# Issuing the stores of the rotated query and key rows from ScalarE in the first stage of an attention-plus-MLP block

## What was changed

The loop over the tiles e leaves the sync engine's program. ACT issues the same stores, to the same places and with the same semaphores, in a new helper, `store_rows`. Inside slot e the pair of tile e-3 is issued after `e32` of tile e and ahead of `e_hi` of tile e-1. The pairs of tiles 5, 6 and 7 are issued at the group's end, the first ahead of the last `e_hi` and the other two behind it, before ACT starts the next group.

```diff
@@ sync engine, project @@
                     sp.dma_start(S["xn"][g, 1], x_lo[b][:, :, :].bitcast(F32)).then_inc(xn_stored[b], DMA)
-                    for e in range(QKT):
-                        qk, hq = e // (QKT // 2), e % (QKT // 2)
-                        sp.wait_ge(elo_ready, QKT * g + e + 3)
-                        for part, src in ((0, e_hi), (1, e_lo)):
-                            dst = S["qk"][qk, part, 4 * hq:4 * hq + 4].rearrange("h d t -> (h d) t")
-                            sp.dma_start(dst[:, bass.ds(g * G, G)], src[e % 2][:, :].bitcast(F32)).then_inc(e_stored[e % 2], DMA)
                     sp.wait_ge(wqo_ready, QPG * (g + 1) + 3)
                     sp.dma_start(S["wt"][g], wqo[:, :].bitcast(F32)).then_inc(wqo_stored, DMA)
@@ new helper @@
+        def store_rows(act, g, e):
+
+            qk, hq = e // (QKT // 2), e % (QKT // 2)
+            act.wait_ge(elo_ready, QKT * g + e + 3)
+            for part, src in ((0, e_hi), (1, e_lo)):
+                dst = S["qk"][qk, part, 4 * hq:4 * hq + 4].rearrange("h d t -> (h d) t")
+                act.dma_start(dst[:, bass.ds(g * G, G)], src[e % 2][:, :].bitcast(F32)).then_inc(e_stored[e % 2], DMA)
@@ ScalarE, slot s of group g, e = s - 4 @@
                             act.activation(e32[e % 2][:, :], pj[(TPG + e) % 3][:, :], ACT.Identity,
                                            bias=bqk[:, e:e + 1]).then_inc(e32_ready, 1)
+                        if e >= 3:
+                            store_rows(act, g, e - 3)
                         if e >= 1:
                             rows_hi(act, g, e - 1)
@@ ScalarE, end of group g @@
                         if list(CHUNK_AT)[k] + 3 >= SLOTS:
                             widen(act, g, k)
+                    store_rows(act, g, QKT - 3)
                     rows_hi(act, g, QKT - 1)
+                    for e in (QKT - 2, QKT - 1):
+                        store_rows(act, g, e)
```

## What the kernel has to compute

```python
xn  = layernorm(x)
qkv = einsum('bsd,ed->bse', xn, w_qkv) + b_qkv          # 16 heads x (q, k, v) x 32
q = q * cos + rotate_half(q) * sin
k = k * cos + rotate_half(k) * sin
scores = where(causal, einsum('bhqd,bhkd->bhqk', q, k) / sqrt(32), min)
attn_out = einsum('bhqk,bhkd->bhqd', softmax(scores), v)
gate, up = split(einsum('bsd,hd->bsh', bf16(xn), ternary_quant(w_gate_up)), 2)
mlp_out  = einsum('bsh,dh->bsd', rms_norm(silu(gate) * up), ternary_quant(w_proj))
out = xn + attn_out + mlp_out
```

## Baseline

| | |
|---|---|
| times of three runs | 4091.43, 4091.84, 4093.28 us; median 4091.84 us |
| span of the profiled execution | 4091.4 us (equal to the lowest of the three times) |
| busy share of the span | PE 88%, PEld 49%, DVE 67%, ACT 44%, POOL 52% |
| busy in 200 to 300 us, in the first stage | PE 75.2, DVE 81.3, ACT 45.8, POOL 48.2 us of 100 |
| granted TensorE clock in 200 to 300 us | 0.85 of full speed |
| DMA in 200 to 300 us | 61% of the 16 DMA engines, 202 GB/s |

### Its profile

One profiled execution on the slowest core, in us unless ns is written; L12 is line 12 of the kernel. 1 busy time (PEld: TensorE's weight loads), 2 busy tenths in 40 slices (PEclk: granted clock), 3 DMA queues, 4 the chain that ended last, 5 costly groups with the idle time before them and its releaser, 6 DMA issues.

```text
span 4091.4 us, 68195 instructions
## 1 busy us (share of the span) xinstructions
PE 3585.5 (88%) x19533; PEld 2013.0 (49%) x19569; DVE 2755.5 (67%) x4586; ACT 1808.1 (44%) x3487; POOL 2118.9 (52%) x1389
## 2 busy tenths in 40 slices
PE   5676679999997999899889899889989998998898
PEld 4555568888884444344344344434434443443443
DVE  6888833333334777777777777767777777777777
ACT  4444432333331545454445444444444454544454
POOL 3544521222222656656566566656656566565665
PEclk8888889999996999999889898989989899998898
DMA  5565551211124020210202012020220202102020
GB/s 186 197 216 177 197 213 47 54 41 41 41 62 93 1 47 1 48 38 10 48 1 47 14 35 47 1 48 1 47 48 1 47 1 48 33 15 48 1 47 6
DMA packets 245959, 235.19 MB, mean 57 GB/s; under 512 B 203680, under 2 KB 203680, under 8 KB 234528
## 3 DMA queue, kind: packets, MB, share of 16 engines
q1 hardware_dynamic: 245600, 230.98, 20.4%
HBM read 142.87 MB, written 88.08 MB: 56 GB/s over the span
## 4 chain that ended last, share of the span: by engine, by line
PE 46%; DVE 11%; issue 9%; ACT 2%; DVEq 1%; DMA 0%; ACTq 0%; SPq 0%
PE st L975 14%; PE pv L991 13%; PE mx L952 10%; DVE rest L1179 3%; PE sums L991 3%; DVE pmax L1164 3%; PE misc L1028 2%; DVE nm L1183 2%; ACT p L1118 2%; DVE nm L1177 1%; DVE nm L1181 1%; PE misc L963 1%; PE misc L1036 1%; PE mx L955 1%; PE st L978 1%
## 5 line engine op out<-in xcount | busy, mean ns | idle before, releaser
L1164 DVE TENSOR_REDUCE pmax<-mx 128x1 f32<-128x512 f32 (+3 forms) x2352 | 1439.6, 641 | 673.0 <-PE mx L952 536.8
L1118 ACT ACTIVATE p<-st 128x512 f32<-128x512 f32 (+3 forms) x2308 | 1207.1, 563 | 1239.2 <-PE st L975 898.6
L1249 POOL TENSOR_TENSOR acc<-acc,p 128x1024 f32<-128x1024 f32 (+2 forms) x832 | 1297.9, 1560 | 764.8 <-ACT p L1118 670.2
L952 PE MATMUL mx<-kst,qst 96*128 96x512 f32 (+3 forms) x2352 | 1003.7, 431 | 182.7 <-DVE pmax L1164 158.9
L975 PE MATMUL st<-qst,kst 99*128 99x512 f32 (+3 forms) x2308 | 1069.0, 464 | 54.5 <-issue 25.4
L975 PEld LDWEIGHTS st<-qst,kst 99*128 99x128 f32 x2308 | 464.1, 201 | 961.3 <-ACT p L1118 662.6
L991 PE MATMUL pv<-p,vh 128*32 128x512 f32 (+3 forms) x4608 | 698.4, 630 | 0.0
L952 PEld LDWEIGHTS mx<-kst,qst 96*128 96x128 f32 x2352 | 492.1, 209 | 266.1 <-DVE pmax L1164 212.8
L1249 POOL TENSOR_TENSOR acc<-p 128x1024 f32<-128x1024 f32 x112 | 265.8, 2373 | 322.8 <-ACT p L1118 320.9
L669 PE MATMUL gu<-m_x_hi,wt 128*128 128x512 f32 x1024 | 399.8, 390 | 24.4 <-DMA wt<-w_ternary 24.4
L670 PE MATMUL gu<-m_x_lo,wt 128*128 128x512 f32 x1024 | 399.5, 390 | 0.0
(11 more groups left out here) (122 smaller groups left out, 4009.6 us busy)
## 6 DMA issues: line engine op xcount, KB each, us to landing
qst<-qk_split SPq DMA_DIRECT2D x51, 512.0 KB, 7.8
kst<-qk_split SPq DMA_DIRECT2D x51, 512.0 KB, 13.3
qk_split<-e_hi SPq DMA_DIRECT2D x64, 256.0 KB, 2.0
qk_split<-e_lo SPq DMA_DIRECT2D x64, 256.0 KB, 2.2
wq<-w_mlp SPq DMA_DIRECT2D x9, 1536.0 KB, 9.5
w_ternary<-wqo SPq DMA_DIRECT2D x8, 1536.0 KB, 6.4
wt<-w_ternary SPq DMA_DIRECT2D x7, 1536.0 KB, 22.1
xg<-x SPq DMA_DIRECT2D x9, 1024.0 KB, 12.2
```

The source lines that it names most:

```text
L952: last = pe.matmul(mx[c % MX_BANKS][:, 0:w], qst[b][0:ROWS, q], kst[b][0:ROWS, kc * G:kc * G + w], start=True, stop=not diag)
L1118: act.activation(pt[r % RING][:, j, w], st[(TPG * r + j) % BANKS][:, w], ACT.Exp, scale=SCALE).then_inc(p_ready, 1)
L1164: dve.reduce_max(pmax[g % 2][:, t, kc:kc + 1], mx[c % MX_BANKS][:, 0:w], axis=AX.X).then_inc(mx_read, 1)
L1249: own.step(pool.tensor_tensor(out, a, b, ALU.add))
```

## Forecast, written ahead of the run

First stage paced by a chain between DVE, ACT and POOL, no engine full; 1.5 + 0.5 + 1.1 = 3.1 us per group, 25 us in eight, part absorbed by other waits: +22 us, 4114 us, range 4094 to 4138.

## On the chip

About level: a run takes 0.23% more time than it did.

The change makes the kernel slightly slower: 4102.76 us, the median of 17 runs (4097.9 to 4104.73), against 4093.28 us for 17 runs of the kernel before; the ratio is 1.0023, 95% interval 1.0016 to 1.0030, or 9.5 us. All of the 10.8 us arises in the first stage: the first matmul of the MLP starts at 551.05 us where it started at 539.60 us, 11.45 us later, and from there to the end the two profiles take 3551.8 us (before) and 3551.2 us (after).

What follows compares the result with a forecast made beforehand.

Steps and rivals of the forecast that it cites:

- Direction, and that nothing is taken off the path: First stage: slower (chance 0.77); ACT's wait before `e_hi` ends with DVE's sum `er`, never a store, so nothing is gained.
- The term of the slots: Inside a group, `e_hi` waits for the late-issued stores of e-3 to land: 1.5 and 0.5 us later at two places.
- The term of the group's end: Pair 5 delays the last `e_hi`, two pairs the next `wa`: about 3.3 us later, PE's slack 2.2, about 1.1 left.
- The way to the other side that the forecast named: ACT's issues cost much less than the sync engine's, later `e_hi` hides in DVE's slack: about 4092 us; faster 0.06.

Runs made afterwards that it cites:

- e32: Not a run: a name of code, ScalarE's activation for tile e in a group's slot, ahead of the stores of tile e-3; no measured time of its own.

## Afterwards

### Why the prediction was right in direction and wrong in size

The forecast was +22 us; measured were +9.5 us. The main cause of what was measured: at the end of each group ScalarE issues the two last pairs of stores (a pair is the stores of `e_hi` and `e_lo` of one tile), four issues that take 3.3 us from the first start to the last end with the weight store of the group in flight, ahead of the next group's first weight chunk; that chunk comes 3.0 to 3.5 us later, and PE, which never stood idle for it before, now stands idle for it, 1.0 to 2.4 us each time. With only those two pairs on ScalarE the kernel took 4102.21 us (+0.23%), as with the whole change; with them moved behind the next group's first weights it took 4091.48 us against 4090.26 us (95% interval of the ratio 0.9990 to 1.0008).

- **Direction, and that nothing is taken off the path: right.** The stores were never waited for, and freeing the sync engine of most of them gave at most 1 us of the stage: with the pairs 0 to 4 on ScalarE and the rest left in place the ratio was 0.9988 and 0.9997 in two comparisons.
- **The term of the slots, 1.5 + 0.5 = 2.0 us per group, 16 us in all: the step that failed.** The forecast took a pair to be issued when the `e32` ahead of it has run, so that `e_hi` would wait for the landing. But ScalarE's sequencer issues the pair of tile 2 at 264.79 us, 2.2 us before that `e32` starts at 266.99, and `e_hi` of tile 4 comes no later than before. The Trainium skill, Perfetto Trace Analysis, Sequencer Loop, says that a sequencer pushes an engine's instructions into a queue and reads on; this trace agrees, with those two starts. With the sequencer held until `e32` had run, 4115.92 us were measured, 13 us over the change alone, and the eight groups took 15.8 us longer: the reckoning of the landing was sound, and its premise was not. Where the forecast counted 0.5 us, at `e_hi` of tile 5, a landing does end the wait in seven of the eight groups, and at tile 6 in four: the `e32` in front of the pair of tile 3 had to wait for PE and held the sequencer until 272.45 us, and the pair went out at 272.59. But ScalarE idles no longer for it than before (2.24 us at 275.38, where it was 2.29). In all, the slots cost 0.9 us in eight groups, where 16 were forecast.
- **The term of the group's end, 1.1 us per group: right for four of seven boundaries between groups, by errors that cancelled.** Measured were 1.0 to 1.1 us at four, 1.7 us at one, and 2.9 and 3.3 us at the two where the clock fell, 12.1 us together. The forecast let the pair of tile 5 delay the last `e_hi` by 1.3 us; it does not (1.55 us of idle time before it, as before). And it gave the other four issues 2.0 us, two pairs of 1.0, where starts from 283.21 to an end at 286.52 show 3.3 us: that the freed sync engine's transfers would lengthen them was not thought of. With the sync engine's weight store and loads held until the pairs had landed, each issue took 0.34 to 0.36 us, and the MLP's first matmul came 2.4 us later than in the kernel before instead of 11.45 us; the loss was 0.11% (0.03 to 0.20%).
- **The fall of the clock was not in the sum.** Behind 1.80 us in which PE stood, its matmuls took 0.63 us instead of 0.39, the lower of its two levels (1.2 and 2.4 GHz), and that boundary grew by 3.3 us, where a boundary of the same kind without a fall grew by 1.7 us. The Trainium skill, TensorE: Matmul & The Clock Gate, What's actually happening, states that the throttled clock is the default and that activity releases it; the trace agrees in that at these boundaries the clock fell only behind standing. But a gap of 2.43 us passed without a fall and one of 1.80 us did not, so the forecast of a single gap stays open.
- **The end of the stage** gave 1.6 us back, as the last weight store no longer stands behind the last rows' stores; this was left out of the sum.
- **The way to the other side that the forecast named is not what happened.** An issue is not cheaper on ScalarE (0.34 us, and 0.33 us on the sync engine), and a late `e_hi` is not hidden in DVE's slack, as the 13 us of the held sequencer show.

0.9 (slots) + 12.1 (boundaries) - 1.6 (end of the stage) = 11.4 us, which is, but for rounding, the 11.45 us by which the MLP's first matmul came later in the profiles.

What stays open: why a store in flight makes the issues of another engine longer. Holding all loads but not the weight store left the issues at up to 1.15 us, and holding the weight store as well made them 0.34 us, so the weight store is enough; which part of the way to the DMA engines holds them, no run shows. Nor does a run show why every second boundary costs more than the others.

### What to carry to other kernels

In this kernel a store issued from a compute engine's program cost by what stands behind it, not by the store: ahead of work that waits for something else anyway it was free, as long as the sequencer could issue it early, and at the head of a chain that another engine waits for, its issue time was on the path. Before such a move, look in the timeline for the last wait ahead of the new issues, which says how early they go out, and for the first instruction behind them and how long its reader could wait (here 2.2 us, and the issues took more). And when the engine that is freed starts its own transfers earlier, count them as a load on the issues that were moved.

### What the runs showed of the hardware that was not expected

- The issue of a 256 KB store took 0.33 to 0.35 us in 122 of 128 cases in the kernel before, and on ScalarE, with all loads held back (4116.00 us), up to 1.15 us within 5 us of a 1.5 MB store from the other queue, though the sync engine issued nothing in that time. The Trainium skill, Perfetto Trace Analysis, DMA Instruction — HWDGE (DVE, Sync), says that the reported window of an issue holds the wait for a shared descriptor generator and the generating; a wait for the sync engine's use of it would not fit that run, where the sync engine's next issue came at 294.87 us, after ScalarE's last (290.51). A large store in flight is not the only thing that lengthens an issue: six of the 128 in the kernel before took 0.48 to 1.06 us on the sync engine, one of them (1.00 us at 279.33 us) with no large transfer of the program in flight.
- ScalarE's stores were issued up to 2.2 us ahead of the activation in front of them, and one added wait for that activation cost the kernel 13 us.
